# The first batch's output projection as a product of high and low parts, two up blocks further back, and position tables loaded tile by tile

**Profiler page.** One profiled execution on the slowest core, in us unless ns is written; L12 is line 12 of the kernel. 1 busy time (PEld: TensorE's weight loads), 2 busy tenths in 40 slices (PEclk: granted clock), 3 DMA queues, 4 the chain that ended last, 5 costly groups with the idle time before them and its releaser, 6 DMA issues.

```text
span 1821.2 us, 37589 instructions
## 1 busy us (share of the span) xinstructions
PE 1708.6 (94%) x14010; PEld 1475.5 (81%) x14010; DVE 1390.0 (76%) x3575; ACT 1020.7 (56%) x2317; POOL 653.9 (36%) x735
## 2 busy tenths in 40 slices
PE   5999999976999999999999999999999999999986
PEld 4888888855888888888888888888888888888876
DVE  4798989864787777777777787777777777777771
ACT  2444444432566656666566665655566665666661
POOL 1233333231333343333333344344434334444332
PEclk8899999977999999999999999999999999999996
DMA  5100000001001000000000001001000000000000
GB/s 175 58 13 13 13 13 13 13 24 43 20 4 39 4 4 5 4 5 4 4 6 4 4 5 50 20 15 50 16 22 16 16 16 16 16 17 16 22 15 25
DMA packets 44246, 38.21 MB, mean 21 GB/s; under 512 B 11272, under 2 KB 42096, under 8 KB 44064
## 3 DMA queue, kind: packets, MB, share of 16 engines
q1 hardware_dynamic: 42976, 34.75, 6.1%
q10 hardware_dynamic: 1088, 1.05, 0.2%
HBM read 23.21 MB, written 8.39 MB: 17 GB/s over the span
## 4 chain that ended last, share of the span: by engine, by line
PE 40%; DVE 20%; DMA 8%; issue 6%; ACT 2%; POOL 1%; DVEq 0%; POOLq 0%; SPq 0%; ACTq 0%
PE psum L1203 13%; PE psum L1124 9%; DMA hs<-x 8%; PE psum L1179 7%; PE psum L1186 4%; DVE r_wide L1603 4%; PE psum L1150 3%; PE psum L1164 2%; DVE probs L1580 2%; DVE t L1539 2%; DVE t L1540 1%; DVE kT L1568 1%; DVE hn L1635 1%; DVE x L1657 1%; POOL rstd L1785 1%
## 5 line engine op out<-in xcount | busy, mean ns | idle before, releaser
L1396 ACT ACTIVATE probs<-probs,nmax,rn 128x256 f32<-128x256 f32 x512 | 300.7, 589 | 130.1 <-DVE nmax L1588 130.1
L1124 PE MATMUL psum<-wqkv,hT 128*128 128x512 f32 x1152 | 303.2, 409 | 14.6 <-ACT sq L1371 9.2
L1766 POOL TENSOR_TENSOR rn<-ss,mhalf 128x8 f32<-128x8 f32 x64 | 133.6, 2088 | 450.1 <-DVE ss L1553 450.1
L1203 PE MATMUL psum<-h2T,w 128*128 128x256 f32 (+1 forms) x2112 | 285.8, 289 | 1.4 <-DVE h2T L1640 1.4
L1203 PEld LDWEIGHTS psum<-h2T,w 128*128 128x128 f32 (+1 forms) x2112 | 262.0, 189 | 8.7 <-issue 5.3
L1124 PEld LDWEIGHTS psum<-wqkv,hT 128*128 128x128 f32 x1152 | 210.1, 191 | 72.6 <-issue 25.9
L1580 DVE CUSTOM_DVE_ANT_0 probs<-psum,mask 128x256 f32<-128x256 f32 x512 | 195.6, 419 | 40.2 <-PE psum L1150 40.1
L1796 POOL TENSOR_TENSOR hid<-gate,hid 128x256 fp32r<-128x256 f32 x192 | 146.1, 761 | 170.0 <-ACT hid L1430 167.5
L1424 ACT ACTIVATE gate<-psum,b 128x256 f32<-128x256 f32 x192 | 91.3, 475 | 178.6 <-PE psum L1203 175.1
L1646 DVE SCALAR_TENSOR_TENSOR gate<-psum,b,gate 128x256 f32<-128x256 f32 x192 | 92.5, 482 | 121.7 <-ACT gate L1424 121.5
L1216 PE MATMUL psum<-w,hid 128*128 128x256 f32 (+2 forms) x1088 | 155.2, 293 | 2.8 <-POOL hid L1796 2.8
(11 more groups left out here) (158 smaller groups left out, 3334.3 us busy)
## 6 DMA issues: line engine op xcount, KB each, us to landing
raw<-in_wqkv SPq DMA_DIRECT2D x3, 1536.0 KB, 7.4
x<-in_x SPq DMA_DIRECT2D x32, 128.0 KB, 2.1
x_scratch<-f_x SPq DMA_DIRECT2D x16, 256.0 KB, 2.1
x1t<-x_scratch SPq DMA_DIRECT2D x16, 256.0 KB, 4.0
out<-x SPq DMA_DIRECT2D x16, 256.0 KB, 2.1
hs<-x SPq DMA_DIRECT2D x64, 63.5 KB
raw<-in_w SPq DMA_DIRECT2D x6, 640.0 KB, 5.5
tab<-in_tables SPq DMA_DIRECT2D x1, 2048.0 KB, 11.7
```

The lines of the kernel that those rows point to most:

```text
L1124: mm = nc.tensor.matmul(psum[:, bank, :], hT[:, b, a, c, 1 - c:1 - c + P], wqkv[:, m, c, j * INNER:(j + 1) * INNER], start=(n == 0), stop= ...
L1203: mm = nc.tensor.matmul(psum[0:n, UP_BANK[r], g * 256:(g + 1) * 256], w1[:, m, c, f0:f0 + n], h2T[:, a, c, :], start=(k == 0), stop=(k == 5))
L1396: a = nc.scalar.activation(one, one, ACT.Exp, bias=nmax[:, h:h + 1], scale=rn[:, b, h:h + 1], accum_out=psm[:, h:h + 1])
L1766: nc.gpsimd.tensor_tensor(rn[:, b, HEADS:2 * HEADS], ss[:, b, HEADS:2 * HEADS], mhalf[:, 0:HEADS], ALU.pow).then_inc(rnorm_k, 1)
```

**Starting point.**

| Quantity | Before |
|---|---|
| Time, median of 3 runs | 1816.21 us |
| Profiled execution, its time / its span | 1823.09 us / 1821.2 us |
| TensorE busy, matmuls (PE) | 1708.6 us, 94% of the span |
| TensorE busy, weight loads (PEld) | 1475.5 us, 81% |
| VectorE (DVE) busy | 1390.0 us, 76% |
| ScalarE (ACT) busy | 1020.7 us, 56% |
| GpSimd (POOL) busy | 653.9 us, 36% |
| Mean granted clock of TensorE | 0.962 of full |
| Projection's matmuls, line 1186 | 512, busy 126.3 us |
| Up products' matmuls, line 1203 | 2112, busy 285.8 us |
| ScalarE copy of 128 x 512 out of PSUM, line 1382 | 587 ns |
| Load of the position tables | 1 transfer of 2048 KB |

**Task.**

```python
def _layer(x, wqkv, qs, ksc, wo, lg, lb, w1, b1, w2, b2):
    h = shift_token(x)
    q, k, v = jnp.split(h @ wqkv, 3, axis=-1)
    ...
    q = l2norm(q) * qs
    k = l2norm(k) * ksc
    q, k = rotary_xpos(q, k)
    o = local_attention(q, k, v)       # 8 heads of 64, a window of 128
    ...
    x = x + o @ wo                     # 512 -> 256
    h = shift_token(x)
    ...
    h = (h - mu) / jnp.sqrt(var + 1e-05) * lg + lb
    h = h @ w1 + b1
    a, g = jnp.split(h, 2, axis=-1)
    h = a * jax.nn.gelu(g, approximate=False)
    return x + h @ w2 + b2
```

**Patch.** For the first batch (b == 0), `oT` is split: ScalarE copies it into a high part, VectorE subtracts to get the low part, and the projection becomes twelve fp32r matmuls (high x high, high x low, low x high for each of four chunks). It stands behind up blocks 0 and 1 in place of block 0 alone. `wo` is split once in each layer, at the layer's first tile, from a full copy that now has two buffers and is loaded early, in tile 2 of the layer before. The second batch keeps the fp32 product. The position tables, one load of all 16 tiles before, are loaded a tile at a time into one buffer.

```diff
@@ -107,14 +107,14 @@
         self.wqkv = sb("wqkv", [P, 2, DC, 3 * INNER], F32R)
         self.raw = sb("raw", [P, DC, 3 * INNER])
-        self.tab = sb("tab", [P, nt, 4, DH])
+        self.tab = sb("tab", [P, 4, DH])
         self.qks = sb("qks", [P, depth, 4, DH])
         self.tile_tab = sb("tile_tab", [P, 2, 4, DH])
         self.ident = sb("ident", [P, P])
         self.mask = sb("mask", [P, 3, 256])
-        self.in_wqkv, self.in_tab, self.in_mask, self.wqkv_high, self.wqkv_ready, self.tab_ready = (
+        self.in_wqkv, self.in_tab, self.in_mask, self.wqkv_high, self.wqkv_ready, self.tab_ready, self.in_scales = (
             ctx.enter_context(nc.semaphore(n))
-            for n in ("in_wqkv", "in_tab", "in_mask", "wqkv_high", "wqkv_ready", "tab_ready"))
+            for n in ("in_wqkv", "in_tab", "in_mask", "wqkv_high", "wqkv_ready", "tab_ready", "in_scales"))
@@ -123,14 +123,21 @@
         sp.dma_start(self.raw[:], src).then_inc(self.in_wqkv, 16)
-    def load_tab(self, sp):
-        sp.dma_start(self.tab[:], self.w["tables"].rearrange("(t p) k d -> p t k d", p=P)).then_inc(self.in_tab, 16)
+    def load_scales(self, sp):
         for l in range(self.depth):
             for n, s in ((0, "q_scale"), (1, "k_scale")):
                 row = self.w[s][bass.ds(l, 1)]
-                sp.dma_start(self.qks[:, l, n], row.partition_broadcast(P)).then_inc(self.in_tab, 16)
-                sp.dma_start(self.qks[:, l, 2 + n, 0:HALF], row[:, HALF:DH].partition_broadcast(P)).then_inc(self.in_tab, 16)
-                sp.dma_start(self.qks[:, l, 2 + n, HALF:DH], row[:, 0:HALF].partition_broadcast(P)).then_inc(self.in_tab, 16)
+                sp.dma_start(self.qks[:, l, n], row.partition_broadcast(P)).then_inc(self.in_scales, 16)
+                sp.dma_start(self.qks[:, l, 2 + n, 0:HALF], row[:, HALF:DH].partition_broadcast(P)).then_inc(self.in_scales, 16)
+                sp.dma_start(self.qks[:, l, 2 + n, HALF:DH], row[:, 0:HALF].partition_broadcast(P)).then_inc(self.in_scales, 16)
+
+    def load_tab(self, sp, g):
+
+        if g > 0:
+            sp.wait_ge(self.in_tab, 16 * g)
+            sp.wait_ge(self.tab_ready, g)
+        t = g % self.nt
+        sp.dma_start(self.tab[:], self.w["tables"][t * P:(t + 1) * P]).then_inc(self.in_tab, 16)
@@ -146,8 +153,9 @@
         g = l * self.nt + t
-        pool.wait_ge(self.in_tab, 16 * (1 + 6 * self.depth))
-        self.nc.gpsimd.tensor_tensor(self.tile_tab[:, g % 2].rearrange("p k d -> p (k d)"), self.tab[:, t].rearrange("p k d -> p (k d)"),
+        pool.wait_ge(self.in_scales, 16 * 6 * self.depth)
+        pool.wait_ge(self.in_tab, 16 * (g + 1))
+        self.nc.gpsimd.tensor_tensor(self.tile_tab[:, g % 2].rearrange("p k d -> p (k d)"), self.tab[:].rearrange("p k d -> p (k d)"),
                                      self.qks[:, l].rearrange("p k d -> p (k d)"), ALU.mult).then_inc(self.tab_ready, 1)
@@ -284,7 +292,8 @@
             shared.load_wqkv(sp, 0)
-            shared.load_tab(sp)
+            shared.load_scales(sp)
+            shared.load_tab(sp, 0)
             shared.load_mask(sp)
@@ -848,7 +857,8 @@
         wqkv, raw, tile_tab = shared.wqkv, shared.raw, shared.tile_tab
         w1 = sb("w1", [P, 2, DC, UPW], F32R)
-        wo = sb("wo", [P, INNER // P, D])
+        wo_full = sb("wo", [P, 2, INNER // P, D])
+        wo = sb("wo_parts", [P, 2, INNER // P, D], F32R)
         w2 = sb("w2", [P, 2, NF * D], F32R)
...
@@ -1024,7 +1039,7 @@
             def load_wo(l):
-                sp.dma_start(wo[:], w["wo"][bass.ds(l, 1)].rearrange("a (c p) n -> p (a c) n", p=P)).then_inc(in_wo, 16)
+                sp.dma_start(wo_full[:, l % 2], w["wo"][bass.ds(l, 1)].rearrange("a (c p) n -> p (a c) n", p=P)).then_inc(in_wo, 16)
@@ -1043,6 +1058,7 @@
                 load_wo(0)
                 load_ffn(0)
+                shared.load_tab(sp, 1)
@@ -1057,11 +1073,6 @@
                 if edge:
                     load_w1(l)
-                if edge and g > 0:
-
-                    plain(sp)
-                    sp.wait_ge(wo_ps, done(l, t - 1, 1))
-                    load_wo(l)
                 if t == 1:
@@ -1070,6 +1081,8 @@
                 if final:
                     load_x1(t - 2)
+                if g + 2 <= LAST:
+                    shared.load_tab(sp, g + 2)
                 shift(l, t, 0)
@@ -1086,6 +1099,10 @@
                     sp.wait_ge(w2_ready, l + 1)
                     shared.load_wqkv(sp, (l + 1) % depth)
+                    if l + 1 < depth:
+                        if l >= 1:
+                            sp.wait_ge(wo_ps, done(l - 1, nt - 1, 1))
+                        load_wo(l + 1)
@@ -1181,9 +1198,18 @@
             def out_proj(l, t, b, bank):
-                pe.wait_ge(oT_kept, done(l, t, b))
-                for c in range(INNER // P):
-                    mm = nc.tensor.matmul(psum[:, bank, 0:D], oT[:, c, :], wo[:, c, :], start=(c == 0), stop=(c == INNER // P - 1))
+                if b == 0:
+                    pe.wait_ge(oT_high, fdone(l, t))
+                    for c in range(INNER // P):
+                        for m in range(2):
+                            nc.tensor.matmul(psum[:, bank, 0:D], oT_parts[:, 0, c, :], wo[:, m, c, :], start=(c == 0 and m == 0), stop=False)
+                    pe.wait_ge(oT_low, fdone(l, t))
+                    for c in range(INNER // P):
+                        mm = nc.tensor.matmul(psum[:, bank, 0:D], oT_parts[:, 1, c, :], wo[:, 0, c, :], start=False, stop=(c == INNER // P - 1))
+                else:
+                    pe.wait_ge(oT_kept, done(l, t, b))
+                    for c in range(INNER // P):
+                        mm = nc.tensor.matmul(psum[:, bank, 0:D], oT[:, c, :], wo_full[:, l % 2, c, :], start=(c == 0), stop=(c == INNER // P - 1))
                 mm.then_inc(wo_ps, 1)
@@ -1269,11 +1295,11 @@
                     pe.wait_ge(h2T_low, fdone(l, t - 1))
                     up(l, t - 1, 0)
+                    up(l, t - 1, 1)
                 if edge:
-                    pe.wait_ge(in_wo, 16 * (l + 1))
+                    pe.wait_ge(wo_ready, l + 1)
                 out_proj(l, t, 0, 5)
                 if g >= 1:
-                    up(l, t - 1, 1)
                     up(l, t - 1, 2)
@@ -1429,6 +1455,19 @@
                 nc.scalar.copy(hid[0:n, 0, r, :], gate[0:n, r % 3, :]).then_inc(hid_high, 1)
+            def high_o(l, t, b):
+                act.wait_ge(oT_kept, done(l, t, b))
+                if fdone(l, t) > 1:
+
+                    act.wait_ge(wo_ps, done(l, t, b) - 2)
+                nc.scalar.copy(oT_parts[:, 0].rearrange("p c n -> p (c n)"), oT[:].rearrange("p c n -> p (c n)")).then_inc(oT_high, 1)
+
+            def split_wo(l):
+                act.wait_ge(in_wo, 16 * (l + 1))
+                if l > 0:
+                    act.wait_ge(wo_ps, done(l, -1, 0))
+                nc.scalar.copy(wo[:, 0].rearrange("p c n -> p (c n)"), wo_full[:, l % 2].rearrange("p c n -> p (c n)")).then_inc(wo_high, 1)
+
             def split_w2(l):
@@ -1457,6 +1496,9 @@
                 if g >= 1:
                     high2(l, t - 1)
+                if edge:
+                    split_wo(l)
+                high_o(l, t, 0)
                 if t == nt - 1 and not last:
@@ -1609,9 +1651,18 @@
                 if not (isinstance(before, int) and before == 0):
-                    dve.wait_ge(wo_ps, before)
+                    if b == 1:
+                        dve.wait_ge(oT_high, fdone(l, t))
+                        dve.wait_ge(oT_low, fdone(l, t))
+                    else:
+                        dve.wait_ge(wo_ps, before)
                 nc.vector.tensor_tensor(oT[:].rearrange("p c n -> p (c n)"), psum[:, bank, :], r_spread[:].rearrange("p c n -> p (c n)"),
                                         ALU.mult).then_inc(oT_kept, 1)
+
+            def low_o(l, t, b):
+                dve.wait_ge(oT_high, fdone(l, t))
+                nc.vector.tensor_tensor(oT_parts[:, 1].rearrange("p c n -> p (c n)"), oT[:].rearrange("p c n -> p (c n)"),
+                                        oT_parts[:, 0].rearrange("p c n -> p (c n)").bitcast(F32), ALU.subtract).then_inc(oT_low, 1)
@@ -1646,6 +1697,11 @@
                                                ALU.add, ALU.mult).then_inc(hid_done, 1)
+            def low_wo(l):
+                dve.wait_ge(wo_high, l + 1)
+                nc.vector.tensor_tensor(wo[:, 1].rearrange("p c n -> p (c n)"), wo_full[:, l % 2].rearrange("p c n -> p (c n)"),
+                                        wo[:, 0].rearrange("p c n -> p (c n)").bitcast(F32), ALU.subtract).then_inc(wo_ready, 1)
+
             def low_w2(l):
@@ -1686,8 +1742,11 @@
                     low2(l, t - 1)
                 sum_squares(l, t, 1)
+                if edge:
+                    low_wo(l)
                 normalise_o(l, t, 0, 5)
                 add_rotated(l, t, 1)
+                low_o(l, t, 0)
                 if g >= 1:
                     gated(l, t - 1, 0)
```

(5 more changed lines are left out.)

**After the run.** About level: a run takes 0.38% less time than it did.

The changed kernel takes 1813.34 us (median of 13 runs, 1802.31 to 1816.44), the kernel before 1817.75 us in the same comparison (13 runs). The medians lie 4.4 us apart; the ratio over all runs is 0.9962 with a 95% interval of 0.9944 to 0.998: less by 6.9 us, at least 3.6 and at most 10.2 (1817.75 times one minus each number), under half a per cent and yet clear of 1. The profiled executions have spans of 1821.2 and 1812.1 us, 9.1 us apart.

What follows compares the result with a forecast made beforehand. TensorE was taken to set the pace, busy 40.70 of 41.47 us in a middle step. Saving 0.23 us in 31 steps gives 7 us, less 3 us paid in the layers' first steps: 4 us, so 1812 us, range 1806 to 1818.

Steps and rivals of the forecast that it cites:

- the size of the projection: Middle step, up block 0 to end of block 1: 4.77 us falls to 4.54 with 36 cheap matmuls, saving 0.23 us.
- The 8.0 us in 33 waits: TensorE's weight load before the first batch's projection waited for oT all 33 times, about 0.24 us each, inside the 1.64 us.
- The hiding: Middle step: ScalarE's 0.59 us copy and VectorE's 0.69 us subtraction finish before TensorE wants the high and low parts.
- the feared way to a slower kernel: ScalarE's oT wait and late table load delay gated products; up block 3 waits 0.3 us each step: about 1822 us, chance 0.17.
- The give-back: First steps of both layers: splitting wo and the parts chain before the residual, 2 us plus 1 us, 3 in all.
- What was charged to the second layer's first step: First step of layer 2: splitting wo and the high and low parts in a chain before the residual, estimated 1 us.
- The position tables cost nothing: Table loads in the steps: 128 KB each, far from TensorE's path, no time charged.

**Why the prediction was right, with two terms too small.**

The forecast was 1812 us, between 1806 and 1818, as the sum of 7 us saved in the steps and 3 us paid in the first steps of the layers. The median is 1813.34 us, and the ratio of 0.9962 says 6.9 us less than before (3.6 to 10.2). The direction and the mechanism hold, but each term was half or less of what the traces show, and that the sum came out so well is luck.

**The main cause.** In each ordinary step of the layers, TensorE's run from up block 0 to the transposes of x fell from 7.73 to 7.23 us, since TensorE no longer waits for oT ahead of the first batch's projection and since the projection in parts takes less of TensorE than the fp32 product. With the new order alone and the fp32 product, a step took 41.24 us (before 41.47, with the whole change 40.97): 0.23 us is the order, 0.27 us the product. The product needs the order: with the parts behind one up block, TensorE waited 22.5 us in all for the high part, a step took 41.97 us, and the kernel 1840.4 us. The order does not need the product: alone it took the kernel to 0.9972 of before (0.9957 to 0.9987), and the whole change to 0.9962 (0.9944 to 0.998). As built, the parts earned nothing that these runs can tell from zero, since a few steps took back what they gained in the others.

**The step was priced at 0.23 us and gave 0.50.** The step of the prediction that failed is the size of the projection, "36 x 0.123 + 0.1 for the first = 4.54 us" against 4.77. Both are the time of two up blocks and the projection. Measured is 4.39 us (904.76 to 909.15), 0.38 less; the other 0.12 us of the 0.50 came off up blocks 2 and 3, which the forecast left as they were. The projection's stretch of 1.64 us, first matmul to first matmul, was taken as its whole cost, 0.24 us of wait included, so the product itself looked no dearer than twelve matmuls of parts. But the fp32 product reaches into the next block: with the order alone its own stretch is 1.54 us against 1.45 us in parts, and the 24 matmuls behind it take 3.02 us against 2.84. Matmul by matmul, eight of fp32 every 0.216 us make 1.73 us, and twelve of parts every 0.120 us make 1.45. The forecast's 0.23 us is what the order alone measured, and so in effect only the wait; the gain of the product, 0.27 us, was left out.

That the wait came out right is luck too. The 8.0 us in 33 waits, read as 0.24 us in each step, hold 0.96 us of the very first step and 2.1 us of the second batch's last projection; in an ordinary step the weight load waited 0.16 us. Nor was it all inside the 1.64 us: the first fp32 matmul came 0.12 us later behind the up block than with the order alone, and the second 0.10 us later behind the first, 0.22 us together.

The Trainium skill, "FP8 and Floating Point Precision", section "TensorE Precision Notes", says that a true FP32 product takes four passes through the array. An estimate from that page, at 2.84 / 24 = 0.118 us a pass: 16 passes against 12, or 1.89 against 1.42 us, 0.47 us saved. The direction agrees; the runs show 0.27 us, and the measurement decides.

**The hiding worked as forecast.** In an ordinary step the high part's copy took 0.63 us (forecast 0.59) and was done 0.69 us before TensorE wanted it, the low part 0.59 us before. The gelu table load did slip behind the copy (907.03 to 908.31), and up block 3 did not wait for it in the ordinary steps, so the feared way to a slower kernel did not come. The Trainium skill, "ScalarE: Activation LUTs", section "What ACT_TABLE_LOAD costs", has about 1283 ns for the load and about 1380 ns for a drain. The load agrees with 1.28 us, and no drain shows: the load starts at 907.03, 0.02 us behind the copy ahead of it, and gelu at 908.32, 0.01 us after the load.

**The give-back was priced at 3 us and is about 8**: 4.43 us in the first step of layer 1, and, against the 0.50 us that each step should have gained, 1.91 + 0.50 in the last tile of layer 1 and 0.55 + 0.50 in its third. The first step of layer 1 lost 4.43 us where 2 were forecast. The split of wo (1.06 us on ScalarE, 1.23 us on VectorE ahead of oT) and the high part of oT lengthened TensorE's wait there from 0.96 to 2.37 us, and only about 1.4 us of the loss is that: behind it the mean granted clock was 0.79 and not 0.91, so more of the work ran at the lower level of 1.2 GHz. With wo split a tile later and the first two tiles in fp32, the stretch was back at 77.51 us (before 77.52) and the clock at 0.91. The second loss was not in the forecast at all: in the last tile of layer 1, ScalarE's 2.77 us copy of the next wqkv came to stand behind the wait for oT, both gelus came late, up block 3 waited 1.30 us for them, and the stretch took 1.91 us more where 0.50 less was due. With the two copies changed over it fell by 2.61 us. The third tile's loss is not the parts': the kernel with the order alone has it too (42.19 us against 41.50 before), with VectorE idle 1.22 us for the shifted rows where it was 0.30; its cause stays open. With the split of wo, the two copies and the load of the next wo moved, the kernel took 1806.69 us, 0.9921 of before (0.9896 to 0.9946).

**What was charged to the second layer's first step, 1 us, is shown only in part.** That stretch was 1.72 us longer in the profiled execution (48.90 us), but a kernel with only the table loads changed shows nearly the same length (48.78 us) at the same granted clock of 0.93, against 0.96 and 47.18 us before. Since 0.50 us less was due, an estimate from these figures is about 0.6 us for the split.

**The position tables cost nothing**, as forecast: alone they gave a ratio of 0.9996 (0.9983 to 1.001).

The two errors, about 8 us too little saved (31 steps of 0.50 us are 15.5, not 7) and 5 too little paid, largely cancelled: 4 us less were forecast and 6.9 measured. That 1812 and 1813.34 us lie closer still is because the kernel before took 1816.21 us in the runs that the forecast started from and 1817.75 in the comparison. What stays open is why an fp32 matmul takes 0.216 us; no run here shows it.

**What to carry to other kernels.**

Price a product on a busy TensorE from its first matmul to a fixed point some blocks behind it, in both kernels, or by the starts of its single matmuls: the start of the next product hides what it pushes into that product. Measure a new order without the new product: here it brought 5.1 us alone, and the whole change 6.9. If a product needs parts made by other engines, put enough independent matmuls in front of it to cover the making; with the same parts a step was 0.50 us shorter with two blocks ahead and 0.50 us longer with one. Before putting a new wait into an in-order engine, look at what in the rare steps stands behind it: a 2.77 us copy that had been free became a 2.4 us loss.

**What the runs showed of the hardware that was not expected.**

- An fp32 product of four 128 x 128 by 128 x 256 chunks ran as eight matmuls 0.216 us apart (1.73 us), and the twelve fp32r matmuls that replace it 0.120 us apart (1.45 us), both at a granted clock of 1.00.
- In the first step of the layers, 1.4 us more of waiting on TensorE cost 4.4 us in all. Behind the wait eight transposes took 1.79 us where they had taken 1.04, at a mean granted clock of 0.79 instead of 0.91; without the longer wait both were as before (eight transposes 1.04 us, clock 0.91).
- The tail after the last step took TensorE 23.56 us at a granted clock of 0.67 in one profile and 20.94 us at 0.79 in the other, with the same 104 matmuls: 2.62 us of the 9.1 between two single profiles, and not due to the change: to the end of the span it was 28.3 us before, 25.7 after and 25.8 with the table loads changed alone.
- A transfer of 63.5 KB of shifted rows landed later in some kernels when a large load was issued 1.7 us behind it: VectorE's idle time for it was 1.13 us with a wo load of 512 KB behind it and 1.22 us with a wqkv load of 1536 KB, against about 0.3 us without a load. In two kernels the same wqkv load as closely behind cost nothing (0.30 us). How long the wqkv load's own issue took went with it: 1.35, 0.78 and 0.53 us of issue with 0.30, 0.62 and 1.22 us of idle time in three kernels. The cause stays open.
